# A ViT block on one core: down products of two tiles one tile later, the power ahead of the mixing on GpSimd, router and copies moved, kept rows brought in as transposes

### What does this kernel compute?

```python
# x: 16 images of 3 x 96 x 96; 16 x 16 patches -> 36 rows + 1 class row, D = 256, float32
h = concat([cls, patches @ W.T + b]) + pos_enc                 # 16 x 37 rows
h = h + attn(layernorm(h))                                     # rotary, softmax over the 37 rows of an image
x = layernorm(h)
probs = softmax(x @ gate_w.T);  vals, idx = top_k(probs, 2)    # 8 experts, 2 kept
weight = scatter(vals / sum(vals))
d1 = (x A1^T) B1^T * 2;  d3 = (x A3^T) B3^T * 2                # rank 16, per expert
act = silu(x @ w_gate.T + d1) * (x @ w_up.T + d3)              # F = 1024, per expert
out = (sum_e weight_e act_e) @ w_down.T + sum_e weight_e (act_e A2^T) B2^T * 2
h = h + out
```

### What does the change do?

In the loop of the last tiles of the first part, the products of tiles 6 and 7 with A2 and w_down move: those of tile 6 from ahead of tile 8 to the middle of tile 8, between its first and second slot, and those of tile 7 from the middle of tile 8 into tile 9. In the last tile `first_ranks(13)` comes ahead of the second slot's up product. TensorE's router and rank products of the second part come after the second shared product of tile 7, and the mask products after `first_ranks(5)`. GpSimd takes the power of the second part's layernorm ahead of weighing and mixing tile 5, no longer tile 6. On ScalarE the split of tile 7's mix and the tanh of the second part's score gap move from tile 7 to tile 8, the tanh between its two SiLUs. On VectorE the splits of the weights of tiles 6 and 7 are spread otherwise around the copy of the probabilities and the normalisation, `score_gap(1)` comes after `gated(8, 0)`, and the low part of tile 7's mix after `gated(8, 1)`. The products with the identity in `residual` get `is_transpose=True`.

```diff
--- before.py
+++ after.py
@@ -383,7 +383,7 @@
             for n in range(NS - 1):
                 if n == 2:
                     rotated_queries(1)
-                elif n == 6:
+                elif n == 5:
                     inv_std("b1", 0, GROUPS[1])
                 weigh_second(n)
                 mix(n)
@@ -554,14 +554,15 @@
             mix_hi_part(1)
             for n in range(3, NS):
                 silu(n, 0)
-                if n != FT:
-                    mix_hi_part(n - 1)
+                mix_hi_part(n - 1)
                 if n == 4:
                     exp_scores(1)
                     act.wait_ge(s_warm, 2)
                     nc.scalar.activation(warm[:], zeros[:, 0:1], ACT.Silu).then_inc(s_warm, 1)
                 elif n == FT - 1:
                     ranks_hi_part(1)
+                elif n == FT:
+                    gap_to_tanh(1)
                 silu(n, 1)
                 if n == FT - 1:
                     mask_copy(1)
@@ -570,9 +571,6 @@
                     v_copy(1)
                 elif n == FT - 2:
                     xT_hi_part("b1")
-                elif n == FT - 1:
-                    mix_hi_part(n)
-                    gap_to_tanh(1)
                 elif n == FT:
                     weight_copy(1)
                 elif n == FT + 1:
@@ -931,19 +929,21 @@
             tile_lo(5, (2,))
             gated(4, 1)
             act_lo_part(4)
-            tile_lo(6)
+            tile_lo(6, (0,))
             copy_probsT(1)
             inv_sums(1)
-            tile_lo(7, (0, 1))
+            tile_lo(6, (1, 2))
+            tile_lo(7, (0,))
             add_attention(1, (0, 1, 2))
             gated(5, 0)
             mix_lo_part(4)
             add_attention(1, (3, 4))
             gated(5, 1)
             act_lo_part(5)
-            tile_lo(7, (2,))
+            tile_lo(7, (1,))
             normalise(1)
             gated(6, 0)
+            tile_lo(7, (2,))
             mix_lo_part(5)
             act_lo_part(6)
             gated(6, 1)
@@ -957,12 +957,12 @@
             gated(7, 1)
             slot_inputs(1, 0, (1,))
             act_lo_part(7)
-            mix_lo_part(FT - 1)
             slot_inputs(1, 1)
+            gated(FT, 0)
             score_gap(1)
-            gated(FT, 0)
             weigh(1)
             gated(FT, 1)
+            mix_lo_part(FT - 1)
             act_lo_part(FT)
             for n in range(FT + 1, NS):
                 gated(n, 0)
@@ -1207,8 +1207,8 @@
                         r = group_rows(h, g)
 
                         nc.tensor.matmul(y_bank(h, m)[:, g * GR:g * GR + r], resid[h][0:r, g, m * P:(m + 1) * P],
-                                         ident[0:r, 0:r], start=g == 0 and (h == 1 or m == 0), stop=False,
-                                         skip_group_check=True)
+                                         ident[0:r, 0:r], is_transpose=True, start=g == 0 and (h == 1 or m == 0),
+                                         stop=False, skip_group_check=True)
 
             def first_ranks(n):
                 h, t = divmod(n, FT)
@@ -1300,17 +1300,17 @@
                     score(1)
                 elif n == 5:
                     weighted_values(1)
-                elif n == FT - 1:
+                common(n, 1)
+                if n == FT - 1:
                     router(1)
                     rank_products(1)
-                common(n, 1)
                 slot_part(n, 0, 1)
                 if n == 3:
                     queries_keys(1, 1)
                 slot_part(n, 1, 0)
+                first_ranks(n - 2)
                 if n == FT - 1:
                     spread_masks(1)
-                first_ranks(n - 2)
                 down(n - 2)
                 if n == FT - 2:
                     transpose_rows("b1")
@@ -1318,16 +1318,14 @@
                 if n == 4:
                     values(1)
                     transpose_probs(1)
+            common(FT, 0)
+            common(FT, 1)
+            slot_part(FT, 0, 0)
+            slot_part(FT, 0, 1)
             first_ranks(FT - 2)
             down(FT - 2)
-            common(FT, 0)
-            common(FT, 1)
-            first_ranks(FT - 1)
-            down(FT - 1)
-            for w in range(2):
-                slot_part(FT, 0, w)
-            for w in range(2):
-                slot_part(FT, 1, w)
+            slot_part(FT, 1, 0)
+            slot_part(FT, 1, 1)
             for n in range(FT + 1, NS):
                 common(n, 0)
                 if n == FT + 1:
@@ -1336,11 +1334,10 @@
                 common(n, 1)
                 slot_part(n, 0, 1)
                 slot_part(n, 1, 0)
+                first_ranks(n - 2)
                 if n == NS - 1:
                     slot_part(n, 1, 1)
-                if n >= FT + 2:
-                    first_ranks(n - 2)
-                    down(n - 2)
+                down(n - 2)
                 if n < NS - 1:
                     slot_part(n, 1, 1)
                 if n == FT + 2:
```

### Where does the old version spend its time?

One profiled execution on the slowest core, in us unless ns is written; L12 is line 12 of the kernel. 1 busy time (PEld: TensorE's weight loads), 2 busy tenths in 40 slices (PEclk: granted clock), 3 DMA queues, 4 the chain that ended last, 5 costly groups with the idle time before them and its releaser, 6 DMA issues. The chain is left out here.

```text
span 152.0 us, 2559 instructions
## 1 busy us (share of the span) xinstructions
PE 143.6 (94%) x936; PEld 127.0 (84%) x936; DVE 92.3 (61%) x241; ACT 61.0 (40%) x141; POOL 36.2 (24%) x54
## 2 busy tenths in 40 slices
PE   6999999989999999989998998989999999999992
PEld 2786966579899999977977997779999999998980
DVE  0225989699858999388966887616242243224652
ACT  3118659943478022960232512248205135133200
POOL 2002520200081723030333040065031505315000
PEclk9999999999999999999999999999999999999999
DMA  5999998000000000000000000000001000000002
GB/s 146 328 367 419 417 412 358 13 0 0 4 0 2 0 4 0 0 0 4 0 2 0 4 0 0 0 2 0 4 0 60 0 0 4 0 0 0 2 0 100
DMA packets 3884, 10.09 MB, mean 66 GB/s; under 512 B 416, under 2 KB 1952, under 8 KB 3872
## 3 DMA queue, kind: packets, MB, share of 16 engines
q1 hardware_dynamic: 3872, 9.93, 17.4%
HBM read 9.32 MB, written 0.61 MB: 65 GB/s over the span
## 5 line engine op out<-in xcount | busy, mean ns | idle before, releaser
L794 DVE TENSOR_TENSOR act_ring<-bank,act_ring 128x222 f32<-128x222 f32 (+1 forms) x32 | 14.8, 463 | 33.2 <-PE bank L990 30.2
L492 ACT ACTIVATE act_ring<-bank 128x222 f32<-128x222 f32 (+1 forms) x32 | 13.3, 416 | 39.8 <-PE bank L990 37.6
L358 POOL TENSOR_TENSOR act_ring<-act_ring,weight 128x222 f32<-128x222 f32 (+1 forms) x15 | 13.6, 904 | 61.2 <-DVE act_ring L794 52.6
L988 PE MATMUL bank<-slot_r_hi,ffn_hi 128*128 128x222 f32 (+1 forms) x64 | 20.5, 320 | 1.0 <-ACT act_ring L492 0.6
L988 PE MATMUL bank<-xT_hi,ffn_hi 128*128 128x222 f32 (+1 forms) x64 | 20.3, 318 | 0.6 <-ACT act_ring L492 0.6
L989 PE MATMUL bank<-xT_lo,ffn_hi 128*128 128x222 f32 (+1 forms) x64 | 19.4, 303 | 0.0
L989 PE MATMUL bank<-slot_r_lo,ffn_hi 128*128 128x222 f32 (+1 forms) x64 | 19.4, 303 | 0.0
L990 PE MATMUL bank<-xT_hi,ffn_lo 128*128 128x222 f32 (+1 forms) x64 | 19.4, 302 | 0.0
L990 PE MATMUL bank<-slot_r_hi,ffn_lo 128*128 128x222 f32 (+1 forms) x64 | 19.3, 302 | 0.0
L597 DVE TENSOR_TENSOR ffn_lo<-ffn_raw,ffn_hi 128x384 fp32r<-128x384 f32 x24 | 15.3, 673 | 0.0
L988 PE MATMUL bank<-mixr_hi,ffn_hi 128*128 128x222 f32 (+1 forms) x48 | 14.7, 307 | 0.0
(11 more groups left out here) (163 smaller groups left out, 309.5 us busy)
## 6 DMA issues: line engine op xcount, KB each, us to landing
ffn_raw<-ffn_w SPq DMA_DIRECT2D x8, 576.0 KB, 12.0
front_sb<-front SPq DMA_DIRECT2D x6, 239.0 KB, 4.5
x_sb<-x SPq DMA_DIRECT2D x1, 555.0 KB, 7.7
valout<-value_w SPq DMA_DIRECT2D x1, 512.0 KB, 6.5
qkw_raw<-qk_w SPq DMA_DIRECT2D x2, 256.0 KB, 6.6
rest<-rest_w SPq DMA_DIRECT2D x1, 392.0 KB, 7.9
x_sb<-x SPq DMA_DIRECT2D x1, 370.0 KB, 7.1
out<-yT SPq DMA_DIRECT2D x2, 185.0 KB, 1.9
```

The source lines that it names most:

```text
L358: nc.gpsimd.tensor_tensor(at, at, weight[h][:, 1, :], ALU.mult).then_inc(act2w, 1)
L492: nc.scalar.activation(act_ring[:, n % 2, slot, 0:TOK[n // FT]], up_bank(n, 0), ACT.Silu).then_inc((silu1, silu2)[slot], 1)
L794: nc.vector.tensor_tensor(at, up_bank(n, 1), at, ALU.mult).then_inc((act1, act2)[slot], 1)
L988: nc.tensor.matmul(dst, w[0], x[0], start=start, stop=False, skip_group_check=open_bank)
```

### How long did it take before?

| | before |
|---|---|
| median of 3 runs | 154.68 us |
| the profiled execution | 153.81 us, span 152.0 us |
| TensorE matmul busy | 143.6 us (94%) |
| VectorE, ScalarE, GpSimd busy | 92.3, 61.0, 36.2 us |
| TensorE busy in 80 to 90, 90 to 95, 95 to 100, 100 to 110 us | 9.34, 4.44, 5.00, 9.23 us |
| granted TensorE clock | 1.00 of full speed all along |

### What did the forecast say?

The prediction took TensorE to bound the kernel, busy 143.6 of 152.0 us. Removed work of 1.5 us and filled waits of 2.8 us, less 1.2 us given back, made -3.1 us: from 154.68 to 151.5 us, range 150.3 to 153.2.

### What happened to the run time?

New time over old: 0.9631, so faster.

The changed kernel takes 148.44 us (median of 4 runs, 147.9 to 148.66) beside 154.33 us for the kernel before (4 runs, 153.35 to 157.33): a ratio of 0.9631, with a 95% interval of 0.9586 to 0.9677. The ratio is taken over fast runs alone, without the slow run of 157.33 us, and so is not the quotient of the two medians.

The account below looks back on a forecast made before the run.

Parts of the forecast that it names:

- TensorE bounds the kernel, so removed work and filled waits count in full: Whole kernel: TensorE busy 143.6 of 152.0 us; removed work gives 1.5 us, filled waits 2.8 us.
- Transposes cost what the transposes of the slot weights cost: Kept rows, second part: 16 passes in 2.35 us become like 8 records in 1.25 us, saving 1.1; first part 0.4 us.
- The copy of the probabilities: Copy on VectorE, moved within tile 6's weight split: the prediction gave it no term or size.
- Router and power: Second part: router waits of 0.7 and 0.3 us and 0.3 us before the transposes of normalised rows would be filled.
- The masks' wait: Mask products of the second part, with less ahead of them, may wait 0.2 us.
- Tiles 8 and 9: Down products would fill 1.1 us of SiLU waits and gated-product waits; the tanh's new place would give time back.
- a new wait behind the tanh: Tile 9's first shared product would wait for tile 8's second SiLU, likely about 1 us.
- The gated products: TensorE's listed waits for a gated product, 0.4 us, would be filled by work lying in the gaps.
- The way to the other side: Slot inputs to SiLU: VectorE lags, TensorE held over 4 us more, transposes save nothing: 156 us; slower by over 2%: 0.03.

### Why the prediction had the sign and the mechanism, and half the size

The kernel went from 154.33 to 148.44 us. The main cause is that TensorE, which bounds the kernel, stands less: of 5.34 us that the stretch from tile 0's first SiLU to the last multiply is shorter (111.62 to 106.28 us), filled waits are worth about four fifths and removed work one fifth. With one part of the change put back at a time, the stretch grew by 1.57 us for the down products of tiles 6 and 7, by 1.11 us for the transposes, 0.87 us for the copy of the probabilities, 0.82 us for the power, 0.65 us for the router, and 0.42 us for the last tile's order. These sum to 5.44 us, so the parts hardly help or hinder each other. The prediction forecast 3.1 us less, 151.5 us. Of the 2.3 us between its sum and these parts, 1.27 us lie in tiles 8 and 9 (1.57 instead of a net 0.3 us), 0.87 us in the copy, 0.37 us in router and power (1.47 instead of 1.1 us), 0.22 us in the last tile (0.42 instead of 0.2 us), and the transposes brought 0.39 us less than forecast (1.11 instead of 1.5 us).

- **TensorE bounds the kernel, so removed work and filled waits count in full.** Right, with one exception: the kept rows of the first part. The prediction gave their transposes 0.4 us. They do take 0.5 us less, but VectorE, busy with the second part's rotary products and splits, reached tile 3's gated product 14.73 us behind the first SiLU either way, and TensorE stood for it. The lead was 0.51 us at tile 3's first SiLU and 0.04 us at the next.
- **Transposes cost what the transposes of the slot weights cost.** Right for the second part: 16 records in 2.35 us became 8 in 1.25 us. With plain products put back the stretch was 1.11 us longer. The Trainium skill says in "Perfetto Trace Analysis", section Transposes, to use a transpose and not a standard matmul for a logical transpose; these rows agree, with 1.1 us for 8 of them.
- **The copy of the probabilities.** This is the first step that failed: the prediction gave it no term at all, though the change moves it ahead of two thirds of a weight split on VectorE, and the profile before listed 0.7 us of TensorE waiting for exactly this copy:

```profile
PE bank L1115 <- DVE probsT L685: 0.7, 1, 0.7
```

  With the copy put back alone behind the whole split, the stretch was 0.87 us longer.
- **Router and power.** The prediction gave 1.3 us, less 0.2 us for the masks: 0.7 and 0.3 us of waits ahead of the router and 0.3 us ahead of the transposes of the normalised rows. One of these was misread: the router's 0.3 us is that of the first part, at 31 us, and the kernel after still has it. The other two were sized by their rows. Put back one at a time, the router's place cost 0.65 us, as much as its row of 0.67 us, and the late power 0.82 us, nearly three times its row of 0.3 us, because the transposes then wait for each group of normalised rows. The sum of 1.47 us came close to the forecast because the misread wait and the undersized one offset each other: that is luck. The masks' wait did not show among TensorE's waits. The router starts no earlier for standing behind the shared product of tile 7 (79.56 us behind it, 79.60 us ahead of it), since the split of its input sets its start; the product fills the time before it.
- **Tiles 8 and 9.** The second and largest step that failed. The prediction set 1.1 us of listed waits for a SiLU and 0.2 us for a gated product against 1 us of a new wait behind the tanh, and so gave the moves around the down products 0.3 us. They are worth 1.57 us together. Both terms were mis-sized. The waits cost more than their rows say: with the move put back the rows list 1.3 us there (1.1 for the SiLUs, 0.2 for a gated product), while the starts of TensorE's products fall back by 2.40 us. And the new wait behind the tanh is 0.3 us by its row, 0.55 us from start to start, not 1 us. The timeline of the kernel after shows why:

```profile
90.68 0.53 DVE L792 TENSOR_TENSOR act_ring<-bank,act_ring 128x370 f32<-128x370 f32 x1
...
91.36 0.41 PE L988 MATMUL bank<-slot_r_hi,ffn_hi 128*128 128x370 f32 x1
91.56 0.16 DVE L761 TENSOR_TENSOR gap<-best 111x4 f32<-111x4 f32 x1
...
91.76 0.20 ACT L461 ACTIVATE gap_tanh<-gap 111x4 f32<-111x4 f32 x1 [2.02 <-DVE gap L761]
91.77 0.33 PE L990 MATMUL bank<-slot_r_hi,ffn_lo 128*128 128x370 f32 x1
91.87 0.46 ACT L492 ACTIVATE act_ring<-bank 128x370 f32<-128x370 f32 x1
...
92.39 0.43 PE L988 MATMUL bank<-xT_hi,ffn_hi 128*128 128x370 f32 x1 [0.29 <-ACT act_ring L492]
```

  The gated product that VectorE makes from 90.68 to 91.21 us, behind the slot inputs and ahead of the gap, also holds TensorE's up products of the second slot: they start at 91.36 us, the last of them at 91.77 us, and only the end of the chain gap, tanh and SiLU sticks out behind them. In the kernel before, one of the two waits for a SiLU hung on the same chain: the tanh ran at 94.21 us, tile 8's first SiLU at 94.32 us right behind it, and TensorE stood for that SiLU until 94.93 us. How much of the 1.57 us comes from the tanh's new place and how much from the products in the gaps, and how much of the 0.55 us is the tanh and how much the SiLU, was not tried.
- **The gated products.** 0.4 us were listed, one half in tile 9 and one in tile 15. With the last tile's order put back the stretch was 0.42 us longer, so the half in tile 15 was worth 0.42 us, twice its row, again as a start-to-start loss (steps of 0.54 and 0.27 us instead of 0.17).
- **Why the rows understate.** TensorE's records overlap: at 370 columns a new one starts every 0.17 us and each lasts 0.33 us, so it ends 0.16 us after the next start. A wait is listed only from the end of the last record to the next start, so 0.16 us of it go unlisted, and the first step after a wait is 0.27 to 0.28 us instead of 0.17. That makes some 0.25 us beyond the row: 0.56 listed, 0.82 lost; 0.21 listed, 0.47 lost. It also fits that busy time fell by 2.7 us, more than the 1.6 us of passes that were removed (1.1 and 0.5 us). The Trainium skill states in "Perfetto Trace Analysis", section Tensor Engine Instruction (MATMUL, LD_WEIGHTS), that the profiler computes a matmul's end from its size and a delay, and does not observe it. That the end is no sign of when the next could start agrees with these rows; that it follows from the size does not quite, since among products of one size, 370 columns, a record that the next follows after 0.17 us lasts 0.33 us and one that it follows after 0.27 us lasts 0.43 us.
- **The way to the other side**, VectorE falling so far behind with the moved weight splits that the chain to the tanh holds TensorE over 4 us longer, did not come: the kernel after was behind the one before at no SiLU, and the new wait cost 0.55 us.

The medians differ by 5.9 us, the aligned traces by 5.3 us. Timed again beside the variants, the kernel before took 153.77 and 153.59 us (medians of 7 runs each), 5.3 and 5.2 us above the 148.44 us, so the first median of before was probably high; the front of the kernel alone varies by up to 1 us from execution to execution, with nothing changed in it.

### What carries over to other kernels?

On an engine whose instructions overlap, size a wait by the step from start to start less the usual step, not by the idle time that is listed: here the waits of 0.21 and 0.56 us at products of 370 columns cost some 0.25 us more, which doubled the small ones. Where the changed program has a slow step at the same place, take that one and not the usual step: ahead of the router 0.24 us remained, and the wait of 0.67 us was worth 0.65 us. Look up at what time each listed wait lies, since one line of a kernel can serve several stages: a wait of 0.3 us was counted here that lay in a stage outside the change. Go through the diff move by move and find for each the row of waits that it touches, also for a small copy in the middle of a list of splits; the one that was passed over here was worth 0.87 us. And to measure parts of half a per cent, compare traces from a common instruction behind the variable front: the shifts repeated to 0.05 us where medians of 4 runs left half a per cent open.

### What did the runs show of the hardware?

A series of products whose inputs are made one after another can wait for each of them with nothing listed: the 8 transposes of normalised rows took 1.21 us when VectorE was making the rows meanwhile, one group every 0.33 us, and 0.97 us when they began later behind it. The program waits group by group, so this is waiting and not slower work.

Some of VectorE's instructions take longer where GpSimd's run beside them. The split of the mix took 1.17 us beside GpSimd's rotation of the queries at 50.5 us and 0.38 us at 77.5 us, where GpSimd did nothing. Of the four groups of normalised rows in the kernel after, the two beside GpSimd's weighing and mixing took 0.75 and 0.79 us and the other two 0.40 us each, as all four do (0.40 to 0.41 us) with the power late. A gated product, which reads a bank of TensorE's, took its usual 0.37 us beside the rotation.
